# A macaron transformer layer: rotation table in two halves, constant rows of the score stacks filled by GpSimd, weight transposes ahead of the routing products

## What was changed

1. The rotation table is stored as two halves, one for each chunk, and loaded by two DMAs with a semaphore each. VectorE no longer waits for it ahead of the layer norm but ahead of the first product that reads it. The norm waits for the last reader of the arena part that it writes (`both(nc.vector, 1, b, "lo")`) instead.
2. The fills of `stq[2..4]` (GpSimd, setup) and `stk[3..4]` (VectorE, setup) leave the setup. GpSimd makes them in the main block, one at each of the core steps 20, 25, 30, 35 and 40, each over all 128 partitions. The first load of a stack waits for all five.
3. In setup, TensorE transposes weights 5, 6 and 7 ahead of the three small products that end the routing weights (`w_ps2`).

```diff
-    return np.stack([cos[:, 0::2].T, cos[:, 1::2].T, -sin[:, 0::2].T, sin[:, 1::2].T], axis=1).astype(np.float32)
+    table = np.stack([cos[:, 0::2].T, cos[:, 1::2].T, -sin[:, 0::2].T, sin[:, 1::2].T], axis=1).astype(np.float32)
+    return np.ascontiguousarray(table.reshape(DK // 2, 4, NC, CH).transpose(0, 2, 1, 3))
...
-        ropet = ar(0, 4, T)
+        ropet = ar(0, NC, 4, CH)
...
                 nc.gpsimd.tensor_tensor(rsim[0:PROJ, 5], rsim[0:PROJ, 5], mhalf[0:PROJ, 0:NE], ALU.pow).then_inc(w_norm, 1)
-                for i in range(2, NSLOT):
-                    nc.gpsimd.memset(stq[i][MROW:P].bitcast(F32), 0.0).then_inc(w_zeroq, 1)
-                    pool.wait_ge(w_zeroq, i + 1)
...
                 for m in range(3, 5):
                     turn(m, ps(m))
+                for m in range(5, 7):
+                    turn(m, ps(m))
+                pe.wait_ge(w_cp, 1)
+                turn(7, ps(0))
                 pe.wait_ge(w_sim, 1)
                 pe.wait_ge(w_rbp, 1)
...
                 mm(ps(7)[:, 448:448 + NE], rbp[0:PROJ, :], rsim[0:PROJ, 6], start=True, stop=True).then_inc(w_ps2, 1)
-                for m in range(5, 7):
-                    turn(m, ps(m))
-                pe.wait_ge(w_cp, 1)
-                turn(7, ps(0))
                 pe.wait_ge(w_wo0, 16)
...
-                for st in stk[3:]:
-                    nc.vector.memset(st[MROW:P].bitcast(F32), 1.0)
                 dve.wait_ge(w_ps2, 1)
...
                     def ready():
                         both(nc.vector, c, b, "up")
-                        nc.vector.wait_ge(s["rope_in"], 16 * b + 16)
+                        both(nc.vector, 1, b, "lo")
...
-                        cs = slice(c * CH, (c + 1) * CH)
-                        nc.vector.tensor_tensor(ra[:, m], src, ropet[:, m, cs], ALU.mult).then_inc(s["rab"][c], 1)
-                        nc.vector.tensor_tensor(rb[:, 1 - m], src, ropet[:, 3 - m, cs], ALU.mult).then_inc(f_freed(c, b, "qk", qk, m), 1)
+                        nc.vector.wait_ge(s[f"rope_in{c}"], 16 * b + 16)
+                        nc.vector.tensor_tensor(ra[:, m], src, ropet[:, c, m], ALU.mult).then_inc(s["rab"][c], 1)
+                        nc.vector.tensor_tensor(rb[:, 1 - m], src, ropet[:, c, 3 - m], ALU.mult).then_inc(f_freed(c, b, "qk", qk, m), 1)
...
+                ROWS = [(stq[i], 0.0) for i in range(2, NSLOT)] + [(stk[i], 1.0) for i in range(3, NSLOT)]
+
                 def core_pool(t, part):
+                    if part == 0 and t >= 20 and t % 5 == 0 and t // 5 - 4 < len(ROWS):
+                        i = t // 5 - 4
+                        st, v = ROWS[i]
+                        nc.gpsimd.memset(st.bitcast(F32), v).then_inc(s["rows"], 1)
...
+                        elif n == 0:
+                            sp.wait_ge(s["rows"], len(ROWS))
                         stack_load(g, hp)
...
-                        sp.dma_start(ropet[:].rearrange("p a t -> p (a t)"),
-                                     rope_d.rearrange("i a t -> i (a t)").unsqueeze(1).broadcast_to([DK // 2, H, 4 * T])).then_inc(s["rope_in"], 16)
+                        for o in range(NC):
+                            sp.dma_start(ropet[:, o].rearrange("p a t -> p (a t)"),
+                                         rope_d[:, o].rearrange("i a t -> i (a t)").unsqueeze(1).broadcast_to([DK // 2, H, 4 * CH])).then_inc(
+                                s[f"rope_in{o}"], 16)
```

More of the change, by code:

```diff
@@ L381, in macaron @@
         plain_names = ("carry st lz f_full f_free0 f_free1 f_free2 stack0 stack1 stack2 stack3 stack4 mrow0 mrow1 v_in r_full r_used "
-                       "mx_comb m_hl t_ps exp_done causal pv_done ypv_done y_rec rope_in").split()
+                       "mx_comb m_hl t_ps exp_done causal pv_done ypv_done y_rec rope_in0 rope_in1 rows").split()
         s = {n: sem(n) for n in plain_names}
```

## The computation

```python
# x: [8, 1024, 256] float32, 16 heads of 16; no affine in the layer norms
x = x + 0.5 * ffn0(ln(x))        # sigmoid gate * (relu(k)**2 @ W_v), token shift
x = x + linear_attn(ln(x))       # chunked causal linear attention, keys normed
x = x + 0.5 * ffn0(ln(x))
x = x + 0.5 * ffn1(ln(x))        # dense product + one of 4 low-rank updates (top-1 routing)
x = x + softmax_attn(ln(x))      # causal, q and k rotated:
#   q = q * cos + rotate_half(q) * sin ; k likewise; cos, sin: [1024, 16]
#   softmax(q @ k.T / 4, causal) @ v, then @ Wo.T
x = x + 0.5 * ffn1(ln(x))
```

## Where the time went without the edit

| | before |
|---|---|
| median of 3 runs | 2870.98 us (2866.55 to 2877.54) |
| the profiled execution | 2865.05 us, span 2863.3 us |
| TensorE matmul (PE) busy | 2601.2 us, 91% |
| VectorE (DVE) busy | 1845.4 us, 64% |
| ScalarE (ACT) busy | 1228.6 us, 43% |
| GpSimd (POOL) busy | 745.0 us, 26% |
| PE busy, 24 to 169 us of the span | 116.45 of 145.00 us, granted clock 0.93 |
| PE busy, 169 to 260 us | 57.83 of 91.00 us, granted clock 0.78, then 0.81 |
| PE busy, 800 to 2400 us | 1519.44 of 1600.00 us, granted clock 0.97 |
| chain that ended last: DMA arena<-rope_table | 6% of the span |

### Its profile

How to read it: one execution, slowest core, us unless ns; L and a number is a source line. 1 busy time by engine, 2 the same in 40 slices (tenths; PEclk the granted TensorE clock), 3 DMA queues, 4 the chain that set the end, 5 groups by cost and what they waited for, 6 DMA issues and landing times.

```text
span 2863.3 us, 45471 instructions
## 1 busy us (share of the span) xinstructions
PE 2601.2 (91%) x15278; PEld 1728.3 (60%) x15278; DVE 1845.4 (64%) x5526; ACT 1228.6 (43%) x2805; POOL 745.0 (26%) x1283
## 2 busy tenths in 40 slices
PE   5875899989999999999999999999998999998996
PEld 4663566556656666566656666566665766655644
DVE  4454666776677657676677766776667666676642
ACT  2321244444444444444444444454444444444452
POOL 3321222223222232223322232222322233221111
PEclk9996899999999999999999999999999998999998
DMA  2024103411333112422144113332134121343311
GB/s 61 1 67 119 23 19 76 125 38 33 64 102 101 45 38 66 121 70 58 28 106 131 42 29 68 94 101 56 28 85 131 43 56 39 102 110 74 78 32 48
DMA packets 134159, 193.92 MB, mean 68 GB/s; under 512 B 46175, under 2 KB 107950, under 8 KB 124590
## 3 DMA queue, kind: packets, MB, share of 16 engines
q1 hardware_dynamic: 132352, 190.89, 26.5%
q10 hardware_dynamic: 1582, 0.13, 0.0%
HBM read 122.29 MB, written 67.63 MB: 66 GB/s over the span
## 4 chain that ended last, share of the span: by engine, by line
PE 69%; DVE 15%; DMA 8%; issue 2%; POOL 2%; ACT 2%; SPq 1%; DVEq 0%; ACTq 0%; POOLq 0%
PE bank L802 9%; PE bank L821 8%; PE bank L787 8%; DMA arena<-rope_table 6%; PE bank L624 5%; PE bank L604 4%; PE bank L573 4%; PE bank L564 3%; PE bank L555 3%; DVE bank L1141 3%; PE bank L715 3%; PE bank L729 3%; PE bank L534 2%; PE bank L659 2%; PE bank L598 2%
## 5 line engine op out<-in xcount | busy, mean ns | idle before, releaser
L1347 ACT ACTIVATE pexp<-bank 128x512 f32<-128x512 f32 (+3 forms) x1536 | 677.2, 499 | 577.4 <-PE bank L802 576.7
L1141 DVE CUSTOM_DVE_ANT_0 bank<-bank,maskneg 128x256 f32<-128x256 f32 (+3 forms) x1024 | 484.6, 511 | 263.1 <-PE bank L787 258.9
L802 PE MATMUL bank<-stq,stk 128*128 128x512 f32 (+3 forms) x1536 | 547.6, 427 | 28.3 <-ACT pexp L1347 23.9
L787 PE MATMUL bank<-stk,stq 128*128 128x512 f32 (+3 forms) x1536 | 507.4, 395 | 68.3 <-DVE mxa L1141 25.3
L802 PEld LDWEIGHTS bank<-stq,stk 128*128 128x128 f32 x1536 | 268.0, 196 | 317.8 <-ACT pexp L1347 192.2
L1144 DVE TENSOR_REDUCE mxa<-bank 128x1 f32<-128x512 f32 x512 | 346.3, 684 | 146.5 <-PE bank L787 142.3
L1495 POOL TENSOR_SCALAR_AFFINE_SELECT pexp<-pexp 128x256 f32<-128x256 f32 x512 | 212.6, 422 | 762.0 <-ACT pexp L1347 761.9
L787 PEld LDWEIGHTS bank<-stk,stq 128*128 128x128 f32 x1536 | 282.3, 198 | 179.8 <-issue 141.4
L821 PE MATMUL bank<-pexp,vsm 128*32 128x512 f32 (+3 forms) x3072 | 345.9, 523 | 20.2 <-POOL pexp L1495 19.9
L1413 POOL TENSOR_SCALAR_AFFINE_SELECT arena<-arena 128x512 f32<-128x512 f32 x128 | 78.4, 636 | 398.4 <-ACT arena L1249 398.4
L534 PE MATMUL bank<-ident,arena 128*128 128x128 f32 x768 | 119.7, 305 | 48.3 <-DVE arena L865 43.7
(11 more groups left out here) (186 smaller groups left out, 4058.3 us busy)
## 6 DMA issues: line engine op xcount, KB each, us to landing
stq<-q_halves SPq DMA_DIRECT2D x128, 256.0 KB
arena<-rope_table SPq DMA_DIRECT2D x8, 2048.0 KB
q_halves<-arena SPq DMA_DIRECT2D x32, 512.0 KB, 2.8
k_halves<-arena SPq DMA_DIRECT2D x32, 512.0 KB, 2.9
stk<-k_halves SPq DMA_DIRECT2D x64, 256.0 KB
stk<-k_halves SPq DMA_DIRECT2D x128, 128.0 KB
v_rows<-arena SPq DMA_DIRECT2D x16, 544.0 KB, 4.1
vsm<-v_rows SPq DMA_DIRECT2D x16, 544.0 KB, 3.7
```

Source lines behind the costliest of these rows:

```text
L787: last = mm(bk[:, col:col + n], stq[b_][:, h % 2, qb * P:(qb + 1) * P], stk[b_][:, h % 2, k0:k0 + n], start=True, stop=True)
L802: mm(ps(j)[:, 0:n], stk[b_][:, j, kb * P:(kb + 1) * P], stq[b_][:, j, (c + 1) * CH - n:(c + 1) * CH], start=True, stop=True).then_inc(s["t ...
L1141: last = nc.vector.tensor_tensor_reduce(out=sc, in0=sc, in1=maskneg[:, CH - n:CH], scale=1.0, scalar=LOWEST, op0=ALU.add, op1=ALU.max, acc ...
L1347: nc.scalar.activation(pexp[:, u % NPX, j, 0:n], ps(j)[:, 0:n], ACT.Exp, scale=DK ** -0.5).then_inc(s["exp_done"], 1)
```

## Expected

Where the change acts first, the prediction took a chain of small steps, not an engine, as the bound. Its terms, -2.2 - 1 - 1 + 1, gave about -3 us of 2871: 2867.5 us, range 2860 to 2874.

## Measured

The kernel needs nearly the same time, 0.37% less.

| | before | after |
|---|---|---|
| median, 15 runs each | 2870.12 us (2862.24 to 2877.54) | 2857.98 us (2846.45 to 2866.3) |
| ratio after / before | | 0.9963, 95% interval 0.9952 to 0.9974 |
| profiled execution | 2865.05 us, span 2863.3 | 2854.86 us, span 2853.1 |
| PE busy, idle in the span | 2601.2, 262.1 us | 2595.9, 257.2 us |

The change is 0.37% faster, 10.6 us of 2870 by the ratio (interval 7.5 to 13.8). The forecast was 3 us.

A forecast was written before the change was run, and what follows sets the result against it.

The forecast's parts named there:

- The table's part: VectorE's layer norms no longer held back by the rope table: 1 us in the first batch, 1 us more in the others.
- the six later stalls: VectorE's table waits after the first batch, 4.4 us; TensorE over nine tenths busy, most hidden; 1 us gain taken.
- The first batch: Rope table holds VectorE's norm back 2.48 us; TensorE works through its other chunk meanwhile, so only 1 us gain taken.
- The setup: With the fills gone, VectorE's closing copies follow TensorE's last product, still near 21.5 us; block ends about 2.2 us earlier.
- The fills: Five fills in GpSimd's stream, first front part: four find idle time, one falls right before the values' scaling; 1 us charged.
- five fills pushing five links: Each fill delays the first batch's chain: 9.2 us against 4.2 gained, about 2876 us; slower by over 0.5%: chance 0.03.

## Review

### Why the prediction had the direction right and the size wrong

The main cause of the measured 0.37% (10.6 us, 7.5 to 13.8) is that VectorE no longer waits for the rotation table ahead of a layer norm but ahead of the first product that reads it. With the table's part of the change alone the kernel took 2857.86 us against 2864.9 (0.25% faster, interval 0.14 to 0.37). With only the wait moved, and the table whole, it took 2859.02 us (0.20% faster, 0.09 to 0.31). With the fills and transposes alone it took 2862.74 us (0.06% faster, from 0.20% faster to 0.09% slower). These runs show that moving the wait alone gives most of the gain. By which way it shortens the kernel is in part open, as said below.

**The table's part: this step failed, by its size.** The prediction gave the table's part 2 us: 1 us for the first batch and 1 us for the 4.4 us of the six later stalls, which it took as mostly hidden because TensorE is over nine tenths busy. Alone, the part measured 7.2 us (4.0 to 10.6), and 5.7 us (2.6 to 8.9) with only the wait moved. The term for the later stalls is the one that the traces contradict. In VectorE's stream the score reduction stands right behind the norm, and it is this reduction that frees TensorE's next bank. A stall of 0.69 us behind the table at 1454.79 us was followed by TensorE idle for 1.00 us on that reduction, against 0.21 us after, and the same holds for all six stalls. TensorE's total wait for these reductions was 22.2 us, and 17.6 us after; with the wait moved alone 17.9, with the fills and transposes alone 22.3. So 4.4 us of stalls came through to TensorE as 4.6 us, where the prediction had them mostly hidden.

That these 4.6 us reach the end of the kernel is argued, not shown. From the second issue of the table to the end TensorE was idle for 162.2 us before, and for 162.1 us with the table's part alone, 162.2 us with the wait moved alone, 159.7 and 162.4 us in the two profiles after, and 159.0 us with the fills made by DMAs. In three of these five, other waits of TensorE gained what this one lost. The change with only the early wait put back, in which the two halves had already ended the later stalls, was 3.1 us faster than before (1.4 slower to 7.7 faster), which fits both with the stalls as the way and without.

**The first batch: neither confirmed nor refuted.** The prediction counted 1 us of a 2.48 us stall, because TensorE had other work. The norm did start earlier, TensorE's transposes only 0.45 us (196.52 against 196.97). From the first issue of the table to the second took 282.72 us before. With the late wait it took 280.7 to 280.8 us in four profiles and 281.82 us in the second profile of the unchanged kernel after; with the early wait kept, 281.85 us with the fills and transposes alone and 281.75 us with the early wait put back. Two profiles of one kernel lie as far apart as the two groups, about 1 us.

**The setup: underestimated.** The prediction said 2.2 us, since TensorE's work looked the same in another order. By its own rows it was 2.6 us (the copy at 24.08 us against a last product at 21.5). It was 3.60 us in this pair (first norm at 21.01 instead of 24.61); over all profiles the first norm started at 24.61 to 25.61 us with the old setup and at 20.72 to 21.69 us with the new. TensorE's last product ended at 20.44 instead of near 21.5: twenty transposes took 4.07 us, where eight and twelve had taken 1.92 and 2.82, and the six products 0.60 and 0.36 us instead of 1.01 and 0.57.

**The fills: the place of the harm was wrong, and its size.** The prediction charged 1 us for a fill standing ahead of the scaling of the values. That fill ran behind the scaling and held up nothing. The harm came on VectorE: four normalizing instructions took 3.22 us beside the first fill on GpSimd and 1.48 us without it, and TensorE waited for them, 1.74 us. The first of the four had the whole of it, 2.26 us instead of 0.52. With the fills made by DMAs the four took 1.48 us again. The Trainium skill, GPSIMD Engine Reference, section 1 (Specifications), says that GpSimd shares its interfaces to SBUF with VectorE and that the two contend when VectorE runs in a 2-port mode or has two inputs in SBUF. VectorE: DVE Perf Modes, section "Mode 2×_2P", in the Trainium skill, names tensor-scalar work between SBUF tensors as what such a mode serves. The trace agrees: 3.22 against 1.48 us for tensor-scalar instructions beside a fill.

Of the 3.60 us, 0.43 us was left at the first issue of the table in this pair. The fill explains 1.74 us of the loss. The rest went in two groups of TensorE's products that took 6.11 instead of 5.35 us and 2.08 instead of 1.13 us, at a lower granted clock (0.69 against 0.88 from 70 to 80 us); they were as slow in a kernel whose fills had not moved (6.50 and 2.08 us), so the fills are not shown to be the cause. The first issue itself came at 169.23, 171.59 and 171.72 us in three profiles with the old setup and at 167.90 to 170.08 us in four with the new one and GpSimd's fills. With the fills made by DMAs it came at 165.17 us. The net of setup and fills was forecast as 1.2 us, and alone they measured 1.7 us with an interval that holds zero.

**The sum.** The prediction's terms add up to 3.2 us, which gives 2867.8 us and not 2867.5. Measured alone, the two parts gained 7.2 and 1.7 us, and together 7.4 us when measured again on another chip (3.4 to 11.5) and 10.6 us in the first measurement (7.5 to 13.8). The rows don't add up to it: the distance from one batch's issue of the table to the next jumps by some 3 us between profiles of the same instructions. The last such distance was 335.16 us before and 330.51 after, and 333.44, 333.97, 333.90, 334.07, 336.27 and 330.11 us in the other six profiles, whatever they changed. The middle distances are the same on both sides (331.75, 330.67, 330.63 us before; 331.40, 331.19, 331.21 after), so even the 0.8 us of TensorE's wait saved in a batch is not to be seen in the batch's length. The medians show the gain; the profiles don't show where it arises.

**The range.** 2860 to 2874 missed 2857.98 on the low side. The pull-back named as the strongest other way, five fills pushing five links, 9.2 us, didn't happen: one fill is shown to have done harm, 1.74 us.

### What to carry to other kernels

A busy share of over nine tenths doesn't make a short stall of another engine harmless. Where that engine frees the full engine's banks in order, look in the timeline at what stands behind the stalled instruction, and whether the full engine's next row names it as releaser. Then look at the full engine's idle time in total as well, since other waits can take the place of the one that went (4.6 us less of one wait, 0 to 3.3 us less idle here), and let the medians of runs with one part of the change decide. A wait for a transfer belongs ahead of the first instruction that reads it; if the transfer lands a microsecond too late, splitting it ended the later stalls here as moving the wait did. A fill moved to an idle GpSimd isn't free when VectorE is on the path: read what VectorE runs beside it. Before reading a lead of a few microseconds out of a pair of profiles, see how far the same moment moves between profiles of the same instructions, 2.5 us here.

### What the runs showed that was not expected

- One table DMA of 2048 KB was waited for until 24.6 us after its issue in a middle batch. Two of 1024 KB, issued one behind the other, had both landed within 23.3 us, which was just enough to end the stall. In the first batch both forms were late: the norm started 22.5 us after the issue with one DMA (169.23 to 191.72), 22.1 us with two (170.08 to 192.13).
- With GpSimd's fills gone from the setup, two small VectorE instructions there ran in a fifth of their time or less: 0.21 us instead of 1.15 (the copy to bdmask) and 0.15 instead of 1.02 (mu). The three profiles with the old setup and the five with the new one agree on this.
- A lead of 4.06 us at 165 us, with the fills made by DMAs, left no trace in the medians: 2857.3 us beside 2857.86 us for a kernel whose first issue of the table came at 171.59 us. Either it is lost later or it is under what 6 and 7 runs tell apart; it wasn't settled.
